# Filler matmuls in TensorE's waits, and five rearrangements at stage borders, in a four-layer network with mixtures of experts

### Which function is being tuned?

```python
def layer(x, i):                      # x: (8, 64, 16, 16); four layers, i = 0..3
    x = x + conv_i(ln_channels(x))    # mixing block, another one in each layer
    t = tokens(x)                     # 2048 tokens of 64
    return untokens(t + moe_i(ln(t))) # 8 experts, top 2
# conv_0: deformable 3x3 sampling; conv_1: 1x1 with a gain; conv_2: 7x7 local attention
def conv_2(x):
    q, k, v = split(einsum('bchw,oc->bohw', x, conv_w))
    key = patches7x7(k) + rpe;  value = patches7x7(v)        # 49 positions
    att = softmax(einsum('bgpc,bgpkc->bgpk', q, key), -1)
    return einsum('bgpk,bgpkc->bgpc', att, value)
def conv_3(x):                        # involution, 9 taps
    x1, x2, x3 = conv1x1(x, w1), unfold3x3_reflect(conv1x1(x, w2)), conv1x1(x, w3)
    h = relu(bn(concat(x1, x2)));  h = relu(bn(wA @ h));  w = wB @ h + bB
    return einsum('bgckn,bckn->bgcn', unfold3x3_reflect(x3), w)
def moe_0_1_2(t): # dense: every expert on every token
    return sum(gate[:, e] * (gelu(t @ W1[e] + b1[e]) @ W2[e] + b2[e]) for e in range(8))
def moe_3(t):     # SwiGLU experts, hidden 682
    h = silu(einsum('nc,ehc->neh', t, w1)) * einsum('nc,ehc->neh', t, w3)
    return einsum('ne,nec->nc', gates, einsum('neh,ech->nec', h, w2))
```

### Which lines change?

It adds matmuls of the identity with constants, whose results nobody reads: 18 before the result of layer 0's sampling is read back, 15 before that of the attention, 3 behind the involution, 7 and 6 while the slots are computed, 9 at the end, and in each of the eight layernorms two of 512 columns and, after each transpose group, one of 256; two more stand before the gates of each dense expert stage. Two of the 49 attention positions are added up by GpSimd instead of TensorE. The attention's output is read by the synchronous queue and by ScalarE's queue, and each block is waited for by itself; the same is done with the expert rows at the end. In the involution the products of block 0 go to PSUM and are added to `X` from there. The weight loads from the second on wait for the first gathered rows; ScalarE touches Silu ahead of the sparse tiles; the group numbers are a prepared bf16 array; one-hot columns are made in quarters; the gate rows of block 0 wait only for their own weights; one fold at the end comes earlier.

```diff
+        TURNS = (18, 15, 3, 7, 6, 9)
+        LN_TURNS = 2
-        POOL_POS = [k for k in range(K2) if k % 9 in (1, 3, 5, 7)][:POOL_VALUES]
+        POOL_POS = [k for k in range(K2) if k % 9 in (1, 3, 5, 7)][:POOL_VALUES] + [44, 46]
-        IPR = [arena(BLK) for _ in range(4)]
+        IPR = [arena(BLK) for _ in range(2)]
+        GROUPS = sb("GROUPS", [P, NGK * N_TILES], BF16)
+        def out_cols(hf, n):
+            return half(SQ, hf).rearrange("p (n q x) -> p n q x", n=HIMG, x=QUART)[:, n]
+        def out_rows(hf, n):
+            return dram(o_d, (n * 32 + hf * 16) * 16 * QUART, [[QUART, C], [4 * 16 * QUART, 4], [1, QUART]])
...
# sync
-            for n, hf in [(n, hf) for n in range(HIMG) for hf in range(HALVES)]:
-                sp.dma_start(half(SQ, hf).rearrange("p (n q x) -> p n q x", n=HIMG, x=QUART)[:, n],
-                             dram(o_d, (n * 32 + hf * 16) * 16 * QUART, [[QUART, C], [4 * 16 * QUART, 4], [1, QUART]])).then_inc(
-                                 S["out2_loaded"], 16)
+            for n in range(HIMG):
+                sp.dma_start(out_cols(0, n), out_rows(0, n)).then_inc(S[f"out2_loaded{n // 2}"], 16)
...
             for i in range(N_TILES):
                 s_ = i % WSLOTS
+                if i == 1:
+                    sp.wait_ge(S["gz_loaded0"], 16)
...
-                for k in range(2):
-                    sp.dma_start(YT[k].rearrange("p (g c) -> p g c", c=C)[:, gs],
-                                 y_d[k * N_TOK:(k + 1) * N_TOK].rearrange("(g p) c -> p g c", p=P)[:, gs]).then_inc(
-                                     S["yt_loaded"], 16)
+                sp.dma_start(YT[0].rearrange("p (g c) -> p g c", c=C)[:, gs],
+                             y_d[0:N_TOK].rearrange("(g p) c -> p g c", p=P)[:, gs]).then_inc(S[f"yt_loaded{b}"], 16)
# gpsimd
+            pool.wait_ge(S["route_loaded"], 128)
+            pool.tensor_copy(GROUPS[:].rearrange("p (n i) -> p n i", n=NGK),
+                             bcast(const2(D_GROUP, NGK), [P, NGK, N_TILES], 2)).then_inc(S["setup_done"], 1)
             layernorm(6)
             for k in range(TAPS):
                 pool.wait_ge(S["inv_used"], 2 * k + 2)
-                pool.tensor_tensor(blk(X, 1), blk(X, 1), IPR[(2 * k + 1) % 4], ALU.add).then_inc(S["inv_added"], 1)
+                pool.tensor_tensor(blk(X, 1), blk(X, 1), IPR[k % 2], ALU.add).then_inc(S["inv_added"], 1)
# scalar
+            act.wait_ge(S["out2_stored"], 16)
+            for n in range(HIMG):
+                act.dma_start(out_cols(1, n), out_rows(1, n)).then_inc(S[f"out2_loaded{n // 2}"], 16)
             layernorm(5)
...
+            act.activation(SG[0][0:1, 0:1], const2(D_ROWNO, 1)[0:1], ACT.Silu)
...
             for i in range(N_TILES - 3, N_TILES):
                 take_rows(i)
+            for s_ in range(3):
+                act.wait_ge(S[f"ys_stored{s_}"], 16 * len(range(s_, N_TILES, 3)))
+            for b in range(NB):
+                gs = slice(b * GT // NB, (b + 1) * GT // NB)
+                act.dma_start(YT[1].rearrange("p (g c) -> p g c", c=C)[:, gs],
+                              y_d[N_TOK:2 * N_TOK].rearrange("(g p) c -> p g c", p=P)[:, gs]).then_inc(S[f"yt_loaded{b}"], 16)
# tensor
+            def idle_turns(n, bank):
+                for _ in range(n):
+                    nc.tensor.matmul(PS[bank][:], IDENT, CST[:, 0:BLK], start=True, stop=True, skip_group_check=True)
...
             # in layernorm(i), after the variance matmuls
+                idle_turns(LN_TURNS, 7)
                 for b in range(NB):
                     pe.wait_ge(S["ln_rb"], 2 * i + b + 1)
...
                     mm.then_inc(S["ln_bc"], 1)
+                    nc.tensor.matmul(PS[7][:, 0:2 * P], IDENT, CST[:, 0:2 * P], start=True, stop=True, skip_group_check=True)
...
-                            pe.wait_ge(S["wts_ready"], 2 * m + 2)
+                            pe.wait_ge(S["wts_ready"], 2 * m + b + 1)
...
                 hidden(0, 0, 1)
+                idle_turns(2, 7)
                 gates(m)
...
+            idle_turns(TURNS[0], 4)
             pe.wait_ge(S["comb_loaded"], 32)
...
+            idle_turns(TURNS[1], 5)
             layernorm(5)
...
+            pe.wait_ge(S["inv_used"], 13)
+            idle_turns(TURNS[2], 2)
             layernorm(7)
             logits(3)
...
+            idle_turns(TURNS[3], 5)
+            pe.wait_ge(S["val_ready"], 2)
             for n in range(NGK):
-                if n % GT == 0:
-                    pe.wait_ge(S["ohq_ready"], n // GT + 1)
+                if n % (GT // 2) == 0:
+                    pe.wait_ge(S["ohq_ready"], n // (GT // 2) + 1)
...
+            idle_turns(TURNS[4], 5)
             pe.wait_ge(S["yrows_ready"], 1)
             turn(0)
...
+            fold(N_TILES - 3)
             down(N_TILES - 1)
-            for i in range(N_TILES - 3, N_TILES):
+            for i in range(N_TILES - 2, N_TILES):
                 fold(i)
+            idle_turns(TURNS[5], 7)
# vector
                 dve.tensor_tensor(VAL[:].rearrange("p (n k i) -> p n k i", k=2, i=N_TILES)[:, :, 1, :], tk(OHI[:], NGK),
-                                  bcast(const2(D_GROUP, NGK), [P, NGK, N_TILES], 2), ALU.mult).then_inc(S["vu_ready"], 1)
+                                  tk(GROUPS[:], NGK), ALU.mult).then_inc(S["val_ready"], 1)
-                for r in range(2):
+                for r in range(4):                      # OHQ in quarters instead of halves
...
-            dve.wait_ge(S["out2_loaded"], 16 * 2 * HIMG)
             for b in range(NB):
+                dve.wait_ge(S[f"out2_loaded{b}"], 16 * 4)
                 dve.tensor_tensor(blk(X, b), blk(X, b), blk(SQ, b), ALU.add).then_inc(S["x_ready"], 1)
...
-                dve.tensor_tensor(IPR[n % 4].rearrange("p (n y x) -> p n y x", n=2, x=W),
+                ipr = PS[k % 2][:] if b == 0 else IPR[k % 2]
+                dve.tensor_tensor(ipr.rearrange("p (n y x) -> p n y x", n=2, x=W),
                                   x3v[:, 2 * b:2 * b + 2, k // 3:k // 3 + H, k % 3:k % 3 + W],
                                   img(PS[2 + n % 6], 0), ALU.mult).then_inc(S["inv_used"], 1)
                 if b == 0:
                     dve.wait_ge(S["inv_used"], n + 1)
-                    ins = dve.tensor_tensor(blk(X, b), blk(X, b), IPR[n % 4], ALU.add)
+                    ins = dve.tensor_tensor(blk(X, b), blk(X, b), ipr, ALU.add)
...
-                    dve.wait_ge(S["yt_loaded"], 16 * 2 * NB)
+                    dve.wait_ge(S[f"yt_loaded{b}"], 32)
```

More of the change, by code:

```diff
@@ L364, in program @@
             mw_loaded mw_ready kv_clear kv_ready kv_done q_ready q_done v2_stored vw_loaded
-            key_ready sprod_ready psprod_ready sprod_used smx_ready sc_ready att_ready attp_ready asum_ready vprod_ready vprod_used pvprod_ready pvprod_used out2_ready out2_stored out2_loaded
+            key_ready sprod_ready psprod_ready sprod_used smx_ready sc_ready att_ready attp_ready asum_ready vprod_ready vprod_used pvprod_ready pvprod_used out2_ready out2_stored out2_loaded0 out2_loaded1
             wb_loaded bn_ready h2_clear x2_ready x3_ready x2_done x3_done ft_ready dft_ready wa_ready h2_ready inv_ready inv_used inv_added
-            zt_ready zt_copied zt_stored oh_ready cnt_ready cntb_ready rank_ready ohi_ready vp_ready vu_ready ohq_ready
+            zt_ready zt_copied zt_stored oh_ready cnt_ready cntb_ready rank_ready ohi_ready val_ready ohq_ready
             inv3_ready rows_ready yrows_ready eidx_ready gz_loaded0 gz_loaded1 gz_loaded2 wt_loaded0 wt_loaded1 wt_loaded2 wt_loaded3 wt_loaded4 wt_loaded5 wpack_stored zg_done zg_copied
             upa_ready upb_ready upc_ready upd_ready silu_done h3_ready down_ready yp_ready fold_ready ys_ready ys_stored0 ys_stored1 ys_stored2
-            yt_loaded yt_ready ysum_ready out_ready
+            yt_loaded0 yt_loaded1 yt_ready ysum_ready out_ready
             far_in far_ready far_known vimg_loaded gen_step
@@ L807, in _ @@
                            OHI[:].rearrange("p (n i) -> p n i", i=N_TILES), ACT.Copy,
-                           scale=const2(D_ROWNO, 1)).then_inc(S["vp_ready"], 1)
+                           scale=const2(D_ROWNO, 1)).then_inc(S["val_ready"], 1)
+            act.activation(SG[0][0:1, 0:1], const2(D_ROWNO, 1)[0:1], ACT.Silu)
             def copy_rows(i):
@@ L1090, in _ @@
                 S["rank_ready"], 1)
-            pe.wait_ge(S["vp_ready"], 1)
-            pe.wait_ge(S["vu_ready"], 1)
+            idle_turns(TURNS[3], 5)
+            pe.wait_ge(S["val_ready"], 2)
             for n in range(NGK):
-                if n % GT == 0:
-                    pe.wait_ge(S["ohq_ready"], n // GT + 1)
+                if n % (GT // 2) == 0:
+                    pe.wait_ge(S["ohq_ready"], n // (GT // 2) + 1)
                 mm = nc.tensor.matmul(PS[6][:, 0:2 * N_TILES], OHQ[:, n * P:(n + 1) * P],
@@ L1240, in slots @@
                 dve.wait_ge(S["ohi_ready"], 1)
+                dve.wait_ge(S["setup_done"], 7)
```

(10 more changed lines are left out.)

### Where does the old version spend its time?

How to read it: one execution, slowest core, us unless ns; L and a number is a source line. 1 busy time by engine, 2 the same in 40 slices (tenths; PEclk the granted TensorE clock), 3 DMA queues, 4 the chain that set the end, 5 groups by cost and what they waited for, 6 DMA issues and landing times.

```text
span 859.4 us, 11707 instructions
## 1 busy us (share of the span) xinstructions
PE 673.5 (78%) x4011; PEld 387.8 (45%) x4011; DVE 482.5 (56%) x764; ACT 291.9 (34%) x523; POOL 283.6 (33%) x227
## 2 busy tenths in 40 slices
PE   6990978737999689997559983999848635999992
PEld 5660867514333443333334432433313334888872
DVE  2302999815445555454999982554575663455441
ACT  1214800003565136634642000456362022444440
POOL 5000366601000311123966941001102403666641
PEclk9995899956999769996999995799969656999996
DMA  7254500010000000001200001000000035776733
GB/s 203 68 99 85 219 1 1 1 49 1 25 21 25 3 8 22 23 22 49 82 1 2 0 0 50 8 26 24 25 0 1 0 101 213 230 242 240 230 101 79
DMA packets 41178, 55.46 MB, mean 65 GB/s; under 512 B 11248, under 2 KB 32368, under 8 KB 40912
## 3 DMA queue, kind: packets, MB, share of 16 engines
q1 hardware_dynamic: 38632, 50.98, 20.4%
q0 software_dynamic: 2496, 3.84, 1.3%
HBM read 46.21 MB, written 13.31 MB: 69 GB/s over the span
## 4 chain that ended last, share of the span: by engine, by line
PE 57%; DVE 22%; DMA 6%; POOL 5%; issue 4%; ACT 3%; SPq 1%; DVEq 0%; POOLq 0%; ACTq 0%
PE ps L895 11%; PE ps L901 10%; PE ps L1117 7%; DVE ARENA L1518 5%; PE ps L952 4%; PE ps L1033 4%; PE ps L1139 4%; POOL RSTD L581 2%; PE ps L889 2%; POOL ARENA L627 2%; PE ps L1106 2%; PE ps L850 2%; DVE ARENA L1550 2%; DVE ARENA L1414 2%; PE ps L874 2%
## 5 line engine op out<-in xcount | busy, mean ns | idle before, releaser
L691 ACT ACTIVATE SQ<-ps 128x512 f32<-128x512 f32 x16 | 9.6, 597 | 225.6 <-PE ps L850 225.6
L705 ACT ACTIVATE GELT<-ps,B 128x512 f32<-128x512 f32 x96 | 58.2, 689 | 35.0 <-PE ps L895 34.9
L895 PE MATMUL ps<-Z,EW 64*128 64x512 f32 x256 | 69.6, 665 | 0.0
L581 POOL TENSOR_TENSOR RSTD<-VEPS,NEGHALF 128x8 f32<-128x8 f32 x16 | 27.1, 1708 | 127.2 <-DVE VEPS L1190 117.8
L1330 DVE SCALAR_TENSOR_TENSOR HWTT<-ps,B,HWTT 128x512 f32<-128x512 f32 x48 | 36.0, 751 | 56.6 <-PE ps L901 55.9
L1117 PE MATMUL ps<-ARENA 64*128 64x128 f32 x468 | 63.8, 284 | 0.0
L1625 DVE TENSOR_TENSOR ARENA<-ARENA,ps 128x512 f32<-128x512 f32 x39 | 26.8, 688 | 62.7 <-ACT ARENA L831 62.7
L1117 PEld LDWEIGHTS ps<-ARENA 64*128 64x128 f32 x468 | 56.2, 191 | 2.9 <-issue 0.2
L674 POOL DMA_INDIRECT GZ<-z_rows,ROWS x39 | 37.9, 972 | 57.7 <-PE ps L1106 30.4
L1550 DVE TENSOR_TENSOR ARENA<-ARENA,ps 128x1024 f32<-128x1024 f32 x48 | 54.4, 1209 | 3.2 <-ACT ps L770 3.2
L1326 DVE COPY HWTT<-ps 128x512 f32<-128x512 f32 x48 | 33.2, 692 | 40.1 <-PE ps L889 39.4
(11 more groups left out here) (244 smaller groups left out, 1408.6 us busy)
## 6 DMA issues: line engine op xcount, KB each, us to landing
ARENA<-w_rows SPq DMA_DIRECT2D x39, 576.0 KB
EW<-in_experts SPq DMA_DIRECT2D x24, 128.5 KB, 2.1
w_rows<-in_swiglu SPq DMA_DIRECT2D x2, 1536.0 KB
z_rows<-ARENA SPq DMA_DIRECT2D x4, 512.0 KB, 4.5
ARENA<-v_scratch SPq DMA_DIRECT2D x32, 55.0 KB
conv_scratch<-ARENA SPq DMA_DIRECT2D x2, 864.0 KB
ARENA<-conv_scratch SPq DMA_DIRECT2D x8, 216.0 KB, 5.7
EW<-in_experts SPq DMA_DIRECT2D x24, 64.0 KB, 1.8
```

What stands on the lines that cost most here:

```text
L581: pool.tensor_tensor(RSTD[:, gs], VEPS[:, gs], NEGHALF[:, gs], ALU.pow).then_inc(S["ln_rstd"], 1)
L705: act.activation(GEL[u % 8], PS[u % 4][:], ACT.Gelu, bias=B1[:, bass.ds(i * 8 + (m * 16 + (u // 8) * 2 + chunk), 1)]).then_inc(S["gelu_don ...
L895: nc.tensor.matmul(PS[2 * chunk + hf][:], half(w1, hf)[:, chunk * P:(chunk + 1) * P], half(blk(Z, b), hf), start=True, stop=True).then_inc ...
```

### How fast was the old version?

| | before |
|---|---|
| median of 3 runs | 859.66 us (856.3 to 859.89) |
| profiled execution | 861.18 us, span 859.4 us |
| mean granted TensorE clock | 0.869 of full speed |
| TensorE matmuls busy | 673.5 us, 78% |
| VectorE busy | 482.5 us, 56% |
| ScalarE busy | 291.9 us, 34% |
| GpSimd busy | 283.6 us, 33% |
| chain that ended last | TensorE 57%, VectorE 22%, DMA 6%, GpSimd 5% |

### Faster or slower?

Change in run time: -3.6%.

The changed kernel takes 825.54 us (median of 4 runs, 824.18 to 832.42) against 857.98 us before (856.05 to 859.89): 32.4 us less, ratio 0.9638 with a 95% interval of 0.9576 to 0.97. The profiled execution has a span of 822.4 us, 37.0 us less than the one before, at a mean granted clock of 0.954 instead of 0.869; it is the fastest of the four runs.

The account below looks back on a forecast made before the run. Bound by short dependent chains, not one engine's throughput, with TensorE working through them at the lower granted clock. Terms 20 + 2 + 3 + 4.5 + 4 + 4 - 2 = 35.5 us, 32 kept: 828 us, range 814 to 843.

Parts of the forecast that it names:

- The clock: Stage borders: fillers in TensorE's waits keep the clock up, 20 us of 39 us, and 2 us more in stretches not listed.
- what fillers cost: First layernorm: TensorE was never idle there, so fillers add 2 us.
- The attention: Two sums leave TensorE (3.5 us) and loads use two queues, but fifteen fillers (13 us) hold TensorE: about 3 us left.
- The involution: Addition at L1604 read from PSUM takes half of 1.33 us: 6 us over nine taps, of which 4.5 should stay.
- Gather and Silu table: First gather no longer competes with six weight loads, and the Silu table is in place: 4 us.
- The end: Last sums, 5.64 us at the lower clock, start with half the rows and run faster: 4 us.
- The way to a slower time: Clock falls anyway, fillers cost 1.75 us each, long runs overrun waits by some 25 us: near 868 us; chance of slower 0.04.

### Why was the prediction right?

The main cause of the measured outcome, 32.4 us less, is two parts of nearly equal size. One is the fillers, matmuls whose results nobody reads, placed where TensorE would wait. The other is the rearrangements. With every filler taken out and all other edits kept the kernel took 843.14 us, 17.1 us less than the kernel before measured beside it. That leaves 15.4 us for the fillers; by the direct difference of the medians, 843.14 - 825.54, it is 17.6.

**The forecast of 828 us came from a sum of 35.5 us, cut to 32; 825.54 us lies 2.5 us off it.** Its direction, its two mechanisms and its total held. That the gain of 32 us was met so closely is in part luck: no reason was given for cutting the sum, and several terms missed in opposite ways.

**The clock, forecast at 22 us less 2 in the first layernorm.** The forecast took busy time times missing clock at the stage borders, 39 us, and counted half. The profile of the changed kernel against that of the one without fillers gives -7.3 and -5.7 us at the first two borders, -1.8 before the attention, -4.3 behind it, -1.3 in the involution, -3.0 behind it and -1.9 at the end: 25 us. This is the favourable side, as the changed kernel's profile is its fastest run; other kernels with the same fillers had 1.3 to 2.3 us less at single places. Two losses stand against it: 4.6 us in the first layernorm and 3.2 behind the attention.

The profile says why the fillers work: the four matmul records after the first read-back take 1.98 us instead of 3.78, with the clock at 0.93 instead of 0.60 in that stretch. Without fillers the mean clock was 0.864 to 0.878, about as before the change (0.852 to 0.876), although there was less to wait for; so shorter chains did not raise it, the work in the waits did. The Trainium skill ("TensorE: Matmul & The Clock Gate", section "Part 1: The HAM clock gate") says that a monitor gates the clock between two levels, 1.2 and 2.4 GHz, by how busy the engine has recently been. By that rule useless work counts like useful work, and the trace agrees: 16.18 us of idleness gave half speed and 15.61 us of fillers gave full speed, to the same matmuls.

**Against it stands what fillers cost.** The forecast gave 2 us for the first layernorm, where TensorE hardly waited (0.68 us). This was mis-sized: its convolution ended 3.3 us later than before the change and 3.9 us later than with these fillers removed. The engine was still at half speed there, so its two fillers took 3.78 us instead of the 1.8 assumed. Timeline of the changed kernel:

```profile
15.49 6.99 PE L885 MATMUL ps<-LN,ARENA 64*128 64x1 f32 x32 [1.25 <-DMA LN<-in_ln]
...
22.40 3.78 PE L863 MATMUL ps<-CST 128*128 128x512 f32 x4
25.98 0.74 PE L892 MATMUL ps<-CST,RB 128*128 128x128 f32 x4
```

The window from 20 to 26 us shows a granted clock of 1.00 over these rows. Over these rows the clock column misleads; the duration of a known record does not.

**The attention, forecast at 3 us because fifteen fillers would hold TensorE.** Measured: 2.6 us (3.5 were forecast) in the stage from which two sums moved to GpSimd, and 0.3 from the two queues, 2.9 in all. Without fillers the two queues and the waits by block gave 3.5 us. With eleven fillers instead of fifteen the layernorm behind started 3.0 us earlier: the forecast was right that the run is too long.

**The involution, forecast at 6 us over nine additions, of which 4.5 should stay.** The 4.5 were right, but by luck, as the reason for them was not. The addition fell from 1.33 to 0.69 us as forecast, but only seven of the nine had taken 1.33 us: in the first two GpSimd was not yet adding. Seven times 0.64 is 4.5 us, and 4.5 us is what the stage gained without fillers, with nothing given back. In the profile of the change it fell by 5.75 us, from 24.86 to 19.11. The other 1.3 us are the clock at its start, where 36 matmul records took 15.72 us instead of 17.41. The fillers do not make sure of that: with no edit near it, the kernel with fewer fillers elsewhere showed 17.41 us again. With the products in SBUF the stage took 24.88 us, because VectorE's addition then ends 0.55 us after GpSimd's, and lasts 1.33 us.

What the forecast did not see is the tie to the fillers. The three behind the involution end TensorE's wait only if the involution is short. With the products in SBUF TensorE idled 3.61 us behind them, the clock fell, and in that profile, of the slowest of four runs, 4.1 us more went by on the way to the gather. With the fillers alone, in the kernel before, it idled 3.62 us there and the layernorm behind ran at half speed too. That is part of why the fillers alone gave 14.8 us.

**Gather and Silu table, forecast at 4 us.** The stages of the change gave 4.0 us: 2.5 from the issue of the gather to its first use, and 1.5 in the tiles behind. With the other weight loads beside it again the first use came 2.0 us later (5.78 against 3.75 us) and the tiles took 1.2 us longer. The Silu table gave little, if anything: in the kernel before, its load of 1.28 us ended 0.43 us before TensorE had the data for the first activation, so it was not what that waited for. In the changed kernel, where TensorE came sooner, the load in its old place would have ended some 0.5 us too late (an estimate: ScalarE was free at 688.61 us, and the activation began at 689.42).

**The end, forecast at 4 us.** It was 3.5: 1.6 without fillers, from the loads on two queues, the waits by block and the earlier fold, and 1.9 from the clock.

**The way to a slower time, fillers that run at half clock and overrun their waits, to 868 us.** It happened in one place, the first layernorm. In the two long waits for a read-back the fillers followed right on work at full clock and ran at 0.43 us a record. Where they did not, in the run of seven fillers while VectorE makes the one-hot columns, the clock had fallen: 14 records took 8.33 us instead of 6.1, and still ended 1.8 us before VectorE had the last quarter of these columns.

```profile
668.19 0.77 PE L1117 MATMUL ps<-CST,ARENA 128*128 128x128 f32 x2 [4.11 <-DVE ARENA L1256]
...
670.46 8.33 PE L863 MATMUL ps<-CST 128*128 128x512 f32 x14
```

What stays open: without fillers the stages gave 4.5 us in the involution, 5.5 at the attention, 2.4 at the gather and 1.6 at the end. How the rest of the 17 us divides among gate rows, one-hot quarters and group numbers, and what the moved sums and the second queue give each when taken out alone, was not measured. Nor is it known why the clock fell at a place in one run and not in the next.

### What carries over to other kernels?

Where one engine's clock follows its activity, price a wait twice: the wait, and the half speed of the work behind it. Fill it with work of known duration that ends just before the data arrive, starting from full clock, and size it again whenever an edit moves either end; put none where the engine has no wait. Look also for VectorE instructions with two SBUF inputs beside a busy GpSimd: moving one operand to PSUM took 0.64 us here from each of the seven additions that overlapped with GpSimd's, and nothing from the two that did not.

### What was not expected of the hardware?

- The same program is granted different clocks from run to run: the four runs of the changed kernel took 824.18, 824.31, 826.78 and 832.42 us at mean clocks 0.954, 0.954, 0.948 and 0.938. The kernel without fillers varied by 2.2 us only (842.54 to 844.71).
- The same instructions behind the same wait can meet either clock. At the border of layers 0 and 1 TensorE waited 1.07 us in the changed kernel and also in the one whose weight loads do not wait. The two fillers behind took 1.96 us in the first and 3.76 in the second, and the border 2.3 us more:

```profile
279.75 1.96 PE L863 MATMUL ps<-CST 128*128 128x512 f32 x4
...
279.01 3.76 PE L861 MATMUL ps<-CST 128*128 128x512 f32 x4
```

- The granted clock of the profile stood at 1.00 from 20 to 26 us while matmuls took twice their time at full clock (3.78 us against 1.96 us for four records of L863 in a later layernorm).
